# Eight-core hyperbolic attention block: a new order of the stages, and seven passes placed on the other of GpSimd and VectorE

## The chip, the cores and the metric

The kernel runs on the 8 cores of one Trainium2 chip. Each core takes one row of the batch (1024 tokens of 128 channels) and computes the whole layer for it; the cores exchange nothing. The metric is the device time in microseconds of the slowest core. In the profile PE is TensorE, DVE is VectorE, ACT is ScalarE, POOL is GpSimd and SP is the queue that issues the DMAs.

## What is computed

The reference, cut to the parts that matter:

```python
x = x + layernorm(attention(layernorm(x)))
x = x + layernorm(ffn(layernorm(x)))       # 128 -> 512 -> 128, ternary weights, relu

# attention: 16 heads of 8 channels, rotary q and k, causal
# 6 heads: softmax(q k / sqrt(8)) v      6 heads: the same with normalised q and k
# 4 heads, hyperbolic, with curvature c:
tq, tk = sqrt(1/c + sum(q*q)), sqrt(1/c + sum(k*k))
arg = maximum(-c * (q k - tq tk), 1 + 1e-7)
dis = sqrt(1/c) * arccosh(arg)
out = softmax(1 / (1e-6 + dis) + causal) v
```

## The kernel before

**Stages and queues.** The work is cut into some 450 stages. The string `ORDER` lists all of them by name, in one order; `in_order()` turns it into `STAGES`, and each of the five engines walks through `STAGES` and runs its own part of each stage. So `ORDER` sets each engine's queue. An engine never goes past a wait: what is behind it in its queue waits too. Data pass between engines by semaphores.

**Steps.** The attention matrix of a core is computed transposed, in halves (chunks) of 512 queries and blocks of 128 keys. A step `k` is a pair (chunk, key block): steps 0 to 3 are chunk 0, 4 to 11 chunk 1. Steps on the diagonal are narrower: 512, 384, 256 and 128 queries for steps 0 to 3 and 8 to 11, 512 for 4 to 7. One group is four heads. Three ordinary groups go through `fill` (scores into PSUM, exponential on ScalarE into `Pt`) and `pv` (weighted sum on TensorE).

**The hyperbolic group** takes more passes in each step, all on four heads at once, in one of four tiles `Rt[k % 4]` of 128 x 4w floats. With u = arg - 1:

- `hs`: TensorE computes the scores in PSUM, VectorE writes u to SBUF (in `Ut`, or in `early` for even steps).
- `hv`: VectorE writes (u + 2) u to `Rt` (L975).
- `h_ln`, `h_root`: ScalarE logarithm and half exponential (L804, L808), the root; then u is added to it, `add_root` (L462).
- `h_cosh`: ScalarE logarithm (L812), the arccosh; then `distance` (L466), four instructions, one per head.
- `h_lnd`, `h_inv`: ScalarE, the inverse (L816, L820); then `shift` (L473), the subtraction of the maximum in `mB`, and on diagonal steps the mask, always on GpSimd (L1288).
- `h_exp` on ScalarE (L827), `h_pv` on TensorE.

`add_root`, `distance` and `shift` run on GpSimd or on VectorE, by the table `CHOICE`, which has an entry for each step. `hv` of step k waits for `h_pv` of step k - 4, since there are four tiles.

**The maxima.** For softmax each query's largest score is found first: `max` units (TensorE into PSUM, L691, a reduction on VectorE, L1048), then small steps on 8 or 16 numbers per partition: `m_split` (L1095 to L1104) and `mts` for ordinary heads, in set 0 (heads 0 to 3) and set 1, and `hm_u`, `hm_dist`, `hm_split` and `mth` (L1055 to L1082) for the hyperbolic ones. Four `mb` stages copy the hyperbolic maximum from PSUM to `mB` (L1088), per half.

**The banks.** All units but `fill` and the weighted sums go through two PSUM banks `psM` in turn: TensorE may fill the next when the engine that reads it has emptied the one before the last.

**Ends.** At the start q and k are split into three bf16 parts, written to memory and loaded back in another layout (`part`, `load`; bundle 0 is group 2 and the hyperbolic group, bundle 1 groups 0 and 1). At the end the tokens are closed in four pieces of 4, 2, 1 and 1 blocks: `oev`, `ot`, `yT`, `proj`, `c_mid`, `c_norm`, `cT`, `f1`, `f2`, `c_out`.

Of the kernel before, what the change touches and what calls it, by code (L numbers as in the profile page):

```python
# [168 lines left out]


ORDER = """
a_stats*2 fills xT a_norm*2 xT qkv*5 square qkv n_power n_term n_root qkv n_scale qkv split*2 part*2 n_power square
hterm n_scale load n_root load w_abs split n_term split w_tot w_tern part hterm part hs h_ln hs*3 h_root hv max_h
fill*2 max1 max_h*2 hs h_cosh hs max_h h_ln max_h*2 max1*2 hs*2 fill hv hs h_root hs pv max1 max_h hv fill max_h h_ln
max_h load fill h_root hm_root max_h*2 h_cosh max_h hm_u hs hm_dist h_lnd max1 h_ln max1 hv hm_split h_root max_h
h_cosh max0 h_lnd m_split1 h_cosh max0*2 fill h_inv mts1 pv h_lnd mth hs*2 pv hs fill mb*2 fill mb pv mb oev fill
max_h h_lnd max0 fill pv hs h_inv*2 hs pv max_h fill max_h max0 fill ot hs pv max_h pv h_exp fill max_h h_inv max_h
fill hs h_pv oev max_h h_exp fill max_h fill max0 pv fill hv max0 load max0 h_exp h_pv hs max_h h_ln fill h_root hv pv
h_pv max0*2 pv max_h*2 h_ln fill max_h max1 fill max_h h_root max_h fill max_h max0 fill hs h_cosh m_split0 ot pv hs
max1 fill max0 h_exp h_cosh hs fill hs mts0 hv fill max_h*2 h_ln h_lnd pv max_h hs pv hs max_h fill hs*2 h_root fill  # L180
max_h*2 pv max_h*2 fill max_h*2 h_pv h_lnd hm_root max1 pv hm_u oev max1 fill hm_dist hv h_cosh fill max1*2 h_ln
hm_split h_root h_inv pv max1*4 fill mth max1*2 h_inv max1*2 mb m_split1 mb*2 pv oev_h mb h_lnd mts1 h_cosh h_inv
h_lnd pv max0 ot fill hs max0 fill max0*2 pv h_exp hs fill hs*2 fill h_inv hs max0 fill oev h_exp max0 h_pv max0*2
fill hs max0 hv h_exp h_ln pv max0 ot pv max0*2 fill ot_h hs fill h_root hs max0 fill max0*2 h_pv h_exp max0 hv h_ln
yT pv max0 h_pv max0*2 fill h_cosh max0*2 fill h_root max0*2 fill h_lnd max0*2 pv max0 m_split0 fill pv mts0 proj fill
pv h_cosh fill hs c_mid pv*2 hs h_inv oev fill*2 h_pv fill c_norm fill hs pv h_lnd fill cT fill ot f1 h_inv pv hv fill
h_ln fill hv f1*2 h_root fill pv fill f1 pv h_ln h_exp h_cosh pv h_root fill h_exp f2 fill h_pv*2 pv oev_h oev ot_h
h_lnd ot h_cosh h_inv fill yT h_lnd h_exp proj pv h_pv oev h_inv oev_h ot c_mid fill pv h_exp oev ot_h h_pv oev_h ot
c_norm yT ot_h proj yT cT proj f1*2 c_mid cT*2 c_mid c_norm*2 c_out f2 f1*2 c_out f2*2 c_out*2
"""  # L190
# [1152 lines left out]
```

## Time and profile before

| | |
|---|---|
| time, median of 3 runs | 282.23 us (282.17 to 283.98) |
| the profiled execution | 281.55 us |
| its span, core 2, the slowest | 279.8 us |
| spans of the 8 cores | 267.4 to 279.8 us |
| busy: TensorE, VectorE, ScalarE, GpSimd | 184.9, 223.7, 180.2, 159.1 us |

The span runs from a core's first to its last instruction; some 1.8 us of the profiled execution lie outside it. An instruction counts as busy from its start to its end, also when something holds it up on the way.

### The profile page before, as it was taken

The numbers are of one execution on the slowest core, as the hardware profiler recorded it, in microseconds if no ns is written. First come the engines' busy times: TensorE is split into PE (matmuls) and PEld (weight loads), VectorE is DVE, ScalarE is ACT, GpSimd is POOL, SyncE is SP. The second block draws the span as 40 slices with busy tenths as digits, with TensorE's granted clock in tenths as the row PEclk, the third lists the DMA queues.
The fourth block names the chain that finished last, engine by engine and source line by source line (L and its number), as shares of the span: only waits on it lengthen the run. The fifth ranks groups of instructions, "written<-read, shape, count | busy, mean of one in ns | idle before, by whom it ended". The sixth has DMA issues, their size and how long they took to land.

```text
span 279.8 us, 3618 instructions; the slowest of 8 cores (267.4 to 279.8 us)
## 1 busy us (share of the span) xinstructions
PE 184.9 (66%) x1114; PEld 82.6 (30%) x1114; DVE 223.7 (80%) x431; ACT 180.2 (64%) x190; POOL 159.1 (57%) x137
## 2 busy tenths in 40 slices
PE   0385223787479989578768406969485839896883
PEld 0232110432143432142321202223123314263562
DVE  3767842789988899989998998897887796767765
ACT  8433530558599999758799407878393934996141
POOL 9855279069685995845636891233353775136322
PEclk9998555559579999959967755889897977999789
DMA  5031446441004000000000000000000000000011
GB/s 146 30 97 15 123 126 214 132 124 59 0 3 144 28 1 0 2 0 2 2 0 0 1 0 2 0 1 0 2 1 1 3 0 0 0 2 0 1 40 38
DMA packets 6356, 9.39 MB, mean 34 GB/s; under 512 B 886, under 2 KB 5342, under 8 KB 5762
## 3 DMA queue, kind: packets, MB, share of 16 engines
q1 hardware_dynamic: 6338, 9.16, 11.4%
q8 instruction: 10, 0.16, 0.2%
q14 instruction: 8, 0.07, 0.1%
HBM read 6.82 MB, written 2.24 MB: 32 GB/s over the span
## 4 chain that ended last, share of the span: by engine, by line
DVE 45%; PE 29%; issue 8%; DMA 7%; SPq 4%; ACT 3%; POOL 3%; POOLq 0%; DVEq 0%; ACTq 0%
DVE mx L1048 11%; DVE Rt L975 7%; DVE Rt L466 6%; PE psM L691 6%; PE psS L633 5%; PE psO L645 5%; DMA KA<-k_parts 4%; PE psM L620 3%; PE psM L664 2%; DVE xn L952 2%; DMA x<-x 2%; DVE Ut L968 2%; DVE mm L1095 2%; DVE early L968 2%; DVE mres L1099 2%
## 5 line engine op out<-in xcount | busy, mean ns | idle before, releaser
L799 ACT ACTIVATE Pt<-psS 128x1024 f32<-128x1024 f32 (+2 forms) x60 | 55.0, 935 | 24.2 <-PE psS L636 12.7
L1048 DVE TENSOR_REDUCE mx<-psM 128x1 f32<-128x512 f32 (+4 forms) x96 | 59.6, 652 | 8.5 <-PE psM L694 4.7
L691 PE MATMUL psM<-KA,QA 128*128 128x512 bf16 (+3 forms) x120 | 43.3, 394 | 26.0 <-DVE mx L1048 10.9
L473 POOL TENSOR_TENSOR Rt<-Rt,mB 128x2048 f32<-128x2048 f32 (+3 forms) x10 | 40.0, 4012 | 22.6 <-ACT Rt L820 15.7
L633 PE MATMUL psS<-QA,KA 128*128 128x512 bf16 (+3 forms) x144 | 43.2, 376 | 1.5 <-ACT Pt L799 1.4
L466 POOL TENSOR_SCALAR Rt<-Rt,rcv 128x512 f32<-128x512 f32 (+3 forms) x40 | 29.8, 745 | 22.1 <-ACT Rt L812 19.6
L645 PE MATMUL psO<-Pt,V 128*32 128x512 f32 (+3 forms) x288 | 33.3, 533 | 1.5 <-ACT Pt L799 0.7
L462 POOL TENSOR_TENSOR Rt<-Rt,early 128x2048 f32<-128x2048 f32 (+1 forms) x5 | 20.4, 4085 | 24.2 <-ACT Rt L808 24.2
L664 PE MATMUL psM<-QA,KA 128*128 128x512 bf16 (+3 forms) x48 | 17.1, 409 | 24.8 <-DVE mx L1048 15.0
L804 ACT ACTIVATE Rt<-Rt 128x2048 f32<-128x2048 f32 (+3 forms) x12 | 17.8, 1480 | 21.1 <-DVE Rt L975 21.1
L691 PEld LDWEIGHTS psM<-KA,QA 128*128 128x128 bf16 x120 | 12.7, 107 | 60.5 <-DVE mx L1048 31.9
L816 ACT ACTIVATE Rt<-Rt 128x2048 f32<-128x2048 f32 (+3 forms) x12 | 17.8, 1481 | 13.2 <-DVE Rt L466 12.6
L462 POOL TENSOR_TENSOR Rt<-Rt,Ut 128x1536 f32<-128x1536 f32 (+2 forms) x6 | 18.7, 3115 | 11.2 <-ACT Rt L808 11.1
L968 DVE TENSOR_SCALAR early<-psM 128x512 f32<-128x512 f32 x20 | 13.3, 684 | 11.7 <-PE psM L664 11.5
L636 PE MATMUL psS<-kb,identb 128*128 128x128 bf16 x96 | 21.2, 246 | 0.0
L633 PEld LDWEIGHTS psS<-QA,KA 128*128 128x128 bf16 x144 | 15.4, 111 | 18.3 <-issue 8.7
L812 ACT ACTIVATE Rt<-Rt 128x2048 f32<-128x2048 f32 (+3 forms) x12 | 17.7, 1475 | 2.8 <-POOL Rt L462 2.8
L466 DVE TENSOR_SCALAR Rt<-Rt,rcv 128x512 f32<-128x512 f32 (+1 forms) x8 | 16.5, 2124 | 3.2 <-ACT Rt L812 3.2
L694 PE MATMUL psM<-kb,identb 128*128 128x128 bf16 x80 | 18.9, 258 | 0.0
L827 ACT ACTIVATE Rt<-Rt 128x2048 f32<-128x2048 f32 (+3 forms) x12 | 17.8, 1482 | 0.1
L808 ACT ACTIVATE Rt<-Rt 128x2048 f32<-128x2048 f32 (+3 forms) x12 | 17.7, 1479 | 0.0
L820 ACT ACTIVATE Rt<-Rt 128x2048 f32<-128x2048 f32 (+3 forms) x12 | 17.6, 1474 | 0.0
(146 smaller groups left out, 361.2 us busy)
## 6 DMA issues: line engine op xcount, KB each, us to landing
QA<-q_parts SPq DMA_DIRECT2D x12, 192.0 KB
KA<-k_parts SPq DMA_DIRECT2D x12, 192.0 KB
q_parts<-sp SPq DMA_DIRECT2D x2, 384.0 KB, 6.9
...
```

Of the source, the lines that this page charges most:

```text
L462: engine.tensor_tensor(tile(k), tile(k), Ut[k % 2][:, :, 0:span(k)[1]], ALU.add).then_inc(pass_done_by, 1)
L466: last = engine.tensor_scalar(tile(k)[:, h, :], tile(k)[:, h, :], rcv[:, h:h + 1], EPS_HYP, ALU.mult, ALU.add)
L473: engine.tensor_tensor(tile(k), tile(k), mB[:, :, t0 - HALF * c:t0 - HALF * c + w], ALU.subtract).then_inc(sub_done[place("shift", k)], 1)
L633: last = nc.tensor.matmul(o, keys(slot, s), queries(slot, t0, w), start=True, stop=not diag, skip_group_check=True)
L636: last = nc.tensor.matmul(o[:, 0:P], identb, mask_kq, start=False, stop=True, skip_group_check=True)
L645: last = nc.tensor.matmul(psO[32 * h:32 * h + 32, int(g == HYP_GROUP), o:o + w], V[:, s, VW * (G * g + h):VW * (G * g + h) + 32], tile[:, ...
L664: last = nc.tensor.matmul(misc(u)[:, w * h:w * h + w], keys(slot, STEPS[k][1]), queries(slot, t0, w), start=True, stop=True, skip_group_ch ...
L691: last = nc.tensor.matmul(o, queries(s, P * tb, P), KA[:, kh, s, 0:kn], start=True, stop=not diag, skip_group_check=True)
L799: nc.scalar.activation(Pt[:, n % PR, hr[0]:hr[1], 0:w], scores_of(i, hr[1] - hr[0], w), ACT.Exp).then_inc(s_free[i % 2], 1)
L968: nc.vector.tensor_scalar(Ut[k % 2][:, h0:h0 + nh, 0:w], misc(u)[:, 0:nh * w].rearrange("p (h t) -> p h t", h=nh), -1.0, ARG_MIN, ALU.mult ...
L975: nc.vector.scalar_tensor_tensor(Rt[:, k % RR, :, 0:w], u_t, 2.0, u_t, ALU.add, ALU.mult).then_inc(v2_ready, 1)
L1048: nc.vector.tensor_reduce(mx[:, kh, i0:i0 + ns, tb], misc(u)[:, 0:ns * kn].rearrange("p (s k) -> p s k", s=ns), AX.X, ALU.max).then_inc(fr ...
```

## The change

`ORDER` is written anew from the first word to the last: the same stages, in another order. Two of its lines, of 20:

```diff
-max_h*2 pv max_h*2 fill max_h*2 h_pv h_lnd hm_root max1 pv hm_u oev max1 fill hm_dist hv h_cosh fill max1*2 h_ln
-hm_split h_root h_inv pv max1*4 fill mth max1*2 h_inv max1*2 mb m_split1 mb*2 pv oev_h mb h_lnd mts1 h_cosh h_inv
+max_h fill*2 oev max_h*2 h_lnd max_h max0 fill*2 max1*2 hm_root max1 pv hm_u h_cosh max1 hm_dist h_ln hv hm_split
+h_root fill h_lnd max1 fill h_inv max1*3 pv mth hs*2 max1*4 m_split1 mb*2 h_cosh mts1 mb*2 pv h_inv hs h_lnd h_inv
```

In `CHOICE` 1 is VectorE and 0 is GpSimd; the columns are steps 0 to 11. Seven entries change: to VectorE go the addition of step 1, the distances of steps 8 and 9 and the subtraction of step 5, to GpSimd the distance of step 10 and the subtractions of steps 10 and 11.

```diff
 CHOICE = {
-    "add_root": [0, 0, 0, 0, 0, 0, 0, 0, 0, 0, 1, 0],
-    "distance": [0, 0, 0, 0, 0, 0, 0, 1, 0, 0, 1, 0],
-    "shift": [0, 0, 0, 0, 0, 0, 0, 0, 0, 0, 1, 1],
+    "add_root": [0, 1, 0, 0, 0, 0, 0, 0, 0, 0, 1, 0],
+    "distance": [0, 0, 0, 0, 0, 0, 0, 1, 1, 1, 0, 0],
+    "shift": [0, 0, 0, 0, 0, 1, 0, 0, 0, 0, 0, 0],
 }
```

Every subtraction now waits for the last `mb` of its half, not only that of the half's first step. The lines of the kernel move up by one or two.

```diff
@@ on VectorE
-                    if STEPS[u[1]][1] == 0:
-                        evacuated(e, ("mb", STEPS[u[1]][0], N_HYP - 1))
+                    evacuated(e, ("mb", STEPS[u[1]][0], N_HYP - 1))
                     shift(nc.vector, u[1])
@@ on GpSimd
-                    if STEPS[u[1]][1] == 0:
-
-                        evacuated(e, ("mb", STEPS[u[1]][0], N_HYP - 1))
-                        e.nop(nofuse=True)
+                    evacuated(e, ("mb", STEPS[u[1]][0], N_HYP - 1))
+                    e.nop(nofuse=True)
                     shift(nc.gpsimd, u[1])
```

**Place 1: VectorE at the distance of step 7** (L466, L464 after; `mB` is the maximum of chunk 1, and in brackets stand the semaphores for which an instruction waits). Before:

```order
L1088 COPY mB<-psM 128x512 [waits misc_full] x2
L1126 COPY oev<-psO 128x512 [waits hpv_done]
L1088 COPY mB<-psM 128x512 [waits misc_full]
L1109 COPY mT<-psM 6x512 [waits misc_full]
L466 TENSOR_SCALAR Rt<-Rt,rcv 128x512 [waits h_cosh]
L466 TENSOR_SCALAR Rt<-Rt,rcv 128x512 x3
L1048 TENSOR_REDUCE mx<-psM 128x1 [waits misc_full]
L1131 RECIPROCAL den<-psM 128x16 [waits misc_full]
```

After:

```order
L1103 TENSOR_TENSOR msp<-mres,msp 128x2x4 [waits m_step1]
L1087 COPY mB<-psM 128x512 [waits sub_done_pool,misc_full]
L1087 COPY mB<-psM 128x512 [waits misc_full]
L464 TENSOR_SCALAR Rt<-Rt,rcv 128x512 [waits h_cosh]
L464 TENSOR_SCALAR Rt<-Rt,rcv 128x512 x3
L1108 COPY mT<-psM 6x512 [waits misc_full]
L1087 COPY mB<-psM 128x512 [waits misc_full] x2
L471 TENSOR_TENSOR Rt<-Rt,mB 128x2048 [waits misc_free1,score_ready]
L967 TENSOR_SCALAR early<-psM 128x512 [waits misc_full]
L1125 COPY oev<-psO 128x512 [waits hpv_done]
```

The four distance instructions moved from behind the fourth copy of `mB` to between the second and the third, and the subtraction of step 5 now follows the fourth.

**Place 2: GpSimd in the same place** (L462 and L460 the addition, L473 and L471 the subtraction). Before:

```order
L466 TENSOR_SCALAR Rt<-Rt,rcv 128x512 x3
L462 TENSOR_TENSOR Rt<-Rt,Ut 128x2048 [waits r_ready]
L473 TENSOR_TENSOR Rt<-Rt,mB 128x2048 [waits score_ready,misc_free1]
L473 TENSOR_TENSOR Rt<-Rt,mB 128x2048 [waits score_ready] x3
L462 TENSOR_TENSOR Rt<-Rt,early 128x2048 [waits r_ready]
L466 TENSOR_SCALAR Rt<-Rt,rcv 128x512 [waits h_cosh]
L466 TENSOR_SCALAR Rt<-Rt,rcv 128x512 x3
L462 TENSOR_TENSOR Rt<-Rt,Ut 128x4x384 [waits r_ready]
```

After:

```order
L464 TENSOR_SCALAR Rt<-Rt,rcv 128x512 [waits h_cosh]
L464 TENSOR_SCALAR Rt<-Rt,rcv 128x512 x3
L460 TENSOR_TENSOR Rt<-Rt,Ut 128x2048 [waits r_ready]
L471 TENSOR_TENSOR Rt<-Rt,mB 128x2048 [waits score_ready,misc_free1] x3
L460 TENSOR_TENSOR Rt<-Rt,early 128x2048 [waits r_ready]
L460 TENSOR_TENSOR Rt<-Rt,Ut 128x4x384 [waits r_ready]
L1223 TENSOR_TENSOR vare_c<-mv_c,epsln 128x4 [waits ln_aggr_c0]
L1225 TENSOR_TENSOR rstd_c<-vare_c,mhalf 128x4 [waits ln_vare_c0]
```

There are three subtractions (steps 4, 6 and 7) for four, and the distances of steps 8 and 9 between and behind the additions are gone to VectorE.

**Place 3: VectorE between `hv` of step 5 and `m_split` of set 0, chunk 0** (L975 and L974 `hv`, L1095 and L1094 the first step of `m_split`). Before:

```order
L1048 TENSOR_REDUCE mx<-psM 128x2 [waits misc_full]
L975 SCALAR_TENSOR_TENSOR Rt<-Ut 128x2048 [waits misc_free1,hpv_done]
L1048 TENSOR_REDUCE mx<-psM 128x1 [waits misc_full] x10
L968 TENSOR_SCALAR early<-psM 128x512 [waits w_ready_pool,misc_full]
L1095 TENSOR_TENSOR mm<-mx 128x4x4 [waits misc_free0]
L1097 TENSOR_SCALAR msp<-mm 128x4x4 [waits m_step0]
L1099 SCALAR_TENSOR_TENSOR mres<-mm,msp 128x4x4 [waits m_step0]
L1102 CAST msp<-mres 128x4x4 [waits m_step0]
```

After:

```order
L974 SCALAR_TENSOR_TENSOR Rt<-early 128x2048 [waits misc_free1,hpv_done]
L974 SCALAR_TENSOR_TENSOR Rt<-Ut 128x2048 [waits misc_free1,hpv_done]
L1047 TENSOR_REDUCE mx<-psM 128x1 [waits misc_full]
L1130 RECIPROCAL den<-psM 128x16 [waits misc_full]
L1132 TENSOR_TENSOR yn<-psM,den 128x4x32 [waits den_ready0]
L1047 TENSOR_REDUCE mx<-psM 128x1 [waits misc_full] x11
L967 TENSOR_SCALAR early<-psM 128x512 [waits w_ready_vector,w_ready_pool,misc_full]
L967 TENSOR_SCALAR early<-psM 128x512 [waits misc_full] x2
L1047 TENSOR_REDUCE mx<-psM 128x1 [waits misc_full] x3
L967 TENSOR_SCALAR early<-psM 128x512 [waits misc_full]
L1094 TENSOR_TENSOR mm<-mx 128x4x4 [waits misc_free0]
L1096 TENSOR_SCALAR msp<-mm 128x4x4 [waits m_step0]
```

The small steps moved from behind ten maxima and one evacuation of `hs` to behind fifteen maxima and four evacuations. The two `hv` now follow each other.

On the SP queue the six loads of bundle 1, half 0, stood ahead of the three writes of half 1 (q, terms, k), and now stand behind them; all other loads follow at once.

## Rows read from the trace of the kernel before

**Rows 1.** The page: span, busy time of each engine, and part 4 by engine

```profile
span 279.8 us, 3618 instructions; the slowest of 8 cores (267.4 to 279.8 us)
PE 184.9 (66%) x1114; PEld 82.6 (30%) x1114; DVE 223.7 (80%) x431; ACT 180.2 (64%) x190; POOL 159.1 (57%) x137
...
DVE 45%; PE 29%; issue 8%; DMA 7%; SPq 4%; ACT 3%; POOL 3%; POOLq 0%; DVEq 0%; ACTq 0%
```

**Rows 2.** Span and mean granted TensorE clock of each core

```profile
core 2: 279.8 us, clock 0.809
core 3: 269.2 us, clock 0.818
core 4: 267.4 us, clock 0.810
```

**Rows 3.** Timeline of core 2: start, us, instruction [idle before, releaser]

```profile
155.36 14.33 DVE L466 TENSOR_SCALAR Rt<-Rt,rcv 128x512 f32<-128x512 f32 x4
...
155.24 13.78 POOL L473 TENSOR_TENSOR Rt<-Rt,mB 128x2048 f32<-128x2048 f32 x3 [3.41 <-DVE mB L1088]
...
169.73 1.91 ACT L816 ACTIVATE Rt<-Rt 128x2048 f32<-128x2048 f32 x1 [12.60 <-DVE Rt L466]
```

**Rows 4.** Timeline of core 4 at the same place

```profile
155.09 1.65 DVE L466 TENSOR_SCALAR Rt<-Rt,rcv 128x512 f32<-128x512 f32 x4
...
154.97 21.70 POOL L473 TENSOR_TENSOR Rt<-Rt,mB 128x2048 f32<-128x2048 f32 x4 [3.91 <-DVE mB L1088]
```

**Rows 5.** Timeline of core 2, VectorE: long instructions and two clean ones

```profile
71.50 2.26 DVE L1057 TENSOR_SCALAR hm<-hm 128x16 f32<-128x16 f32 x1
...
114.11 4.19 DVE L1095 TENSOR_TENSOR mm<-mx 128x16 f32<-128x16 f32 x1
...
118.33 0.20 DVE L1097 TENSOR_SCALAR msp<-mm 128x16 bf16<-128x16 f32 x1
...
136.58 2.16 DVE L1055 TENSOR_TENSOR hm<-mx 128x16 f32<-128x16 f32 x1
...
182.26 4.26 DVE L975 SCALAR_TENSOR_TENSOR Rt<-early 128x2048 f32<-128x2048 f32 x1
...
194.54 5.21 DVE L975 SCALAR_TENSOR_TENSOR Rt<-Ut 128x1536 f32<-128x1536 f32 x1
...
208.80 3.27 DVE L1099 SCALAR_TENSOR_TENSOR mres<-mm,msp 128x16 f32<-128x16 f32 x1
...
223.70 5.63 DVE L952 TENSOR_SCALAR xn<-x,mv_c,rstd_c 128x128 f32<-128x128 f32 x4 [0.24 <-POOL rstd_c L1227]
...
268.47 1.11 DVE L952 TENSOR_SCALAR xn<-xn,mv_c,rstd_c 128x128 f32<-128x128 f32 x4
```

**Rows 6.** Timeline of core 2, three GpSimd passes

```profile
113.72 4.54 POOL L462 TENSOR_TENSOR Rt<-Rt,Ut 128x2048 f32<-128x2048 f32 x1 [0.89 <-ACT Rt L808]
...
142.58 2.99 POOL L466 TENSOR_SCALAR Rt<-Rt,rcv 128x512 f32<-128x512 f32 x4 [3.88 <-ACT Rt L812]
...
208.58 3.44 POOL L462 TENSOR_TENSOR Rt<-Rt,Ut 128x1536 f32<-128x1536 f32 x1
```

**Rows 7.** Groups by shape, VectorE and GpSimd: busy us, mean ns of one

```profile
L1048 DVE TENSOR_REDUCE mx<-psM 128x1 f32<-128x512 f32 x60 | 39.1, 685 | 3.9 <-PE psM L691 2.5 <-PE psM L694 0.7
L975 DVE SCALAR_TENSOR_TENSOR Rt<-Ut 128x2048 f32<-128x2048 f32 x2 | 4.6, 2282 | 0.0
...
L462 POOL TENSOR_TENSOR Rt<-Rt,Ut 128x1536 f32<-128x1536 f32 x2 | 6.9, 3444 | 0.2
```

**Rows 8.** Timeline of core 2, passes that VectorE has before

```profile
241.43 1.23 DVE L462 TENSOR_TENSOR Rt<-Rt,early 128x1024 f32<-128x1024 f32 x1 [0.62 <-ACT Rt L808]
...
246.52 2.17 DVE L466 TENSOR_SCALAR Rt<-Rt,rcv 128x256 f32<-128x256 f32 x4 [3.20 <-ACT Rt L812]
...
252.75 1.29 DVE L473 TENSOR_TENSOR Rt<-Rt,mB 128x1024 f32<-128x1024 f32 x1
```

**Rows 9.** Timeline of core 2, the first TensorE work on heads of bundle 1

```profile
53.88 0.27 PE L691 MATMUL psM<-KA,QA 128*128 128x128 bf16 x1 [1.47 <-DMA KA<-k_parts]
```

More of the change, by code:

```diff
@@ L171 @@
 ORDER = """
[L172 to L180, printed above, removed]
-max_h*2 pv max_h*2 fill max_h*2 h_pv h_lnd hm_root max1 pv hm_u oev max1 fill hm_dist hv h_cosh fill max1*2 h_ln
@@ L182 @@
-hm_split h_root h_inv pv max1*4 fill mth max1*2 h_inv max1*2 mb m_split1 mb*2 pv oev_h mb h_lnd mts1 h_cosh h_inv
[L183 to L186, printed above, removed]
@@ L187 @@
-h_ln fill hv f1*2 h_root fill pv fill f1 pv h_ln h_exp h_cosh pv h_root fill h_exp f2 fill h_pv*2 pv oev_h oev ot_h
-h_lnd ot h_cosh h_inv fill yT h_lnd h_exp proj pv h_pv oev h_inv oev_h ot c_mid fill pv h_exp oev ot_h h_pv oev_h ot
-c_norm yT ot_h proj yT cT proj f1*2 c_mid cT*2 c_mid c_norm*2 c_out f2 f1*2 c_out f2*2 c_out*2
+a_stats*2 a_norm*2 fills xT qkv*4 n_power square xT n_root qkv*2 n_scale qkv*2 split*2 part*2 w_abs n_term square
+n_term hterm w_tern n_power n_root load n_scale w_tot split*2 part hterm part hs*5 fill*2 hv hs max_h*5 hs h_ln max1*3
@@ new lines @@
+max_h*4 max1 hs h_root hs h_cosh hv h_ln max_h*2 hs hv h_root fill*2 max1 pv h_ln fill hm_u max1 hm_root hm_dist hs
+hm_split h_root h_ln load hv m_split1 pv*2 h_cosh load h_lnd load h_cosh fill max_h mts1 max_h*2 hs*3 fill h_root fill
+mth max0*2 h_lnd*2 h_cosh mb*2 h_inv fill hs fill pv mb*2 h_inv*2 oev max0*2 h_lnd fill*2 pv max_h h_inv max_h pv
+max_h*3 h_exp hs fill ot max_h fill max0 pv*2 hs*2 h_exp max_h*2 fill hs fill oev h_pv hv pv fill hv fill h_pv h_ln
+fill max_h h_root fill pv*2 ot max1 max0 h_ln max0*3 h_root max0*2 fill max0 fill max_h*2 pv h_exp max_h hs*3 h_exp
@@ new lines @@
+max_h*3 fill*2 hs m_split0 h_cosh*2 max1 h_pv*2 mts0 hv pv fill*2 pv hs*2 h_ln max_h*2 pv*2 hs*2 h_root max_h*3 h_lnd
+max_h fill*2 oev max_h*2 h_lnd max_h max0 fill*2 max1*2 hm_root max1 pv hm_u h_cosh max1 hm_dist h_ln hv hm_split
+h_root fill h_lnd max1 fill h_inv max1*3 pv mth hs*2 max1*4 m_split1 mb*2 h_cosh mts1 mb*2 pv h_inv hs h_lnd h_inv
+oev_h ot fill*2 pv oev max0*2 fill max0 pv max0 fill max0*3 pv h_exp*2 ot_h max0 hs fill h_pv fill*2 hv hs*3 h_inv
+h_exp fill max0 h_ln h_root h_exp max0*2 h_pv max0*7 fill hs max0 ot h_ln fill hv pv*2 max0*4 fill max0*2 h_root
@@ L190 @@
+m_split0 yT pv fill*2 mts0 proj h_cosh pv*2 h_cosh h_pv fill*2 pv fill*2 h_lnd fill oev c_mid fill pv hs*2 h_inv hs
+fill*2 c_norm h_lnd hv pv cT fill h_pv ot f1 h_inv h_ln*2 hv f1 h_exp f1*2 h_root*2 pv*2 fill*2 h_cosh f2 h_exp fill*2
+h_cosh h_pv pv h_pv pv h_lnd h_inv oev_h h_lnd oev fill*2 ot ot_h yT pv*2 h_inv oev h_exp*2 proj h_pv oev_h ot ot_h yT
+oev c_mid h_pv oev_h ot ot_h c_norm proj yT cT proj c_mid*2 f1 c_norm*2 f1 f2 cT*2 c_out*2 f1*2 f2*2 c_out*2
 """
@@ L651, in also_evacuated @@
             def also_evacuated(u, v):
+                assert UNIT_AT[v] < UNIT_AT[u]
                 if UNIT_AT[u] % 2 != UNIT_AT[v] % 2:
```

## The prediction

> **What bounds the kernel now.** I read first the spans of all cores, then the page, then VectorE's timeline beside GpSimd's, and last the groups by shape.
>
> No engine is full: VectorE is busy 223.7 of 279.8 us, TensorE 184.9, ScalarE 180.2, GpSimd 159.1, and VectorE holds 45% of the chain that ended last [rows 1]. The reader is to see next that VectorE's 223.7 us are not all work. In core 2 the four distance instructions of step 7 take 14.33 us, and they run beside three subtractions of GpSimd that take 13.78 us [rows 3]. In core 4 the same four instructions take 1.65 us, and there it is GpSimd that is held up: four subtractions take 21.70 us [rows 4], where one takes 4.5. So an instruction of VectorE whose inputs lie in SBUF and a GpSimd pass over SBUF keep each other out, and one of VectorE's four waits for each of the three passes: 14.33 - 1.65 = 12.7 us lost. ScalarE idles 12.60 us behind it [rows 3]. Cores 3 and 4 have spans of 269.2 and 267.4 us, core 2 one of 279.8 [rows 2]: the start of both engines lies 0.12 us apart in both kinds of core, so which one is held out is decided by next to nothing, and the slowest core pays.
>
> The same happens in small. Steps on 16 numbers per partition, which cost 0.2 us when nothing holds them (118.33), take 2.26, 4.19, 2.16 and 3.27 us, the square `hv` of step 8 takes 4.26 us for 2.28, that of step 9 takes 5.21 us for 1.7 (an estimate, three quarters of 2.28), and four normalisations 5.63 us for 1.1 (268.47) [rows 5, 7]. Each ends when a GpSimd pass ends: 114.11 + 4.19 = 118.30 beside 113.72 + 4.54 = 118.26, and 208.80 + 3.27 = 212.07 beside 208.58 + 3.44 = 212.02 [rows 5, 6]. Over their clean costs the seven lose 2.1 + 4.0 + 2.0 + 2.0 + 3.5 + 3.1 + 4.5 = 21.2 us. The maxima, which read PSUM, average 685 ns over 60 and aren't stretched [rows 7].
>
> A rule of the Trainium skill says the same (SBUF — State Buffer, "Who interferes with whom"): VectorE and GpSimd share a pair of ports as an exclusive lock, whoever issues first has it for its whole instruction, and reductions never contend. The trace agrees: the 14.33 us and the 1.65 us are the two issue orders.
>
> **The change, part by part.** Sums are made against the profiled execution, 281.55 us with a span of 279.8; the median of the three timed runs, 282.23, is 0.7 above it.
>
> *Step 7's distance.* It stays on VectorE, but now stands between the second and third copy of `mB` (half 1), and GpSimd's subtractions wait for the fourth copy, which is behind it in VectorE's own queue. No GpSimd subtraction can run beside it. The other pass that could, the addition of step 7, must be done before ScalarE's arccosh, for which the distance waits. So the 12.7 us are gone in every core. What they are worth is read from the cores that escape: the slowest of them is 269.2 against 279.8 [rows 2], so 10.6 us. That is the first term: -10.6, and it is no less than 10 unless another thing is late there.
>
> *Small steps caught.* In the new order `m_split` of set 0, half 0, comes 15 maxima and 4 evacuations after `hv` of step 5, and the additions of steps 4 and 5 are asked for one behind the other; at 0.6 us a piece VectorE is there after some 11.5 us, when the second addition has just ended: the 4.0 us go. `hm_u` of half 1 comes 13 maxima, 4 evacuations and a copy (10.9 us) after `hv` of step 6, while ScalarE takes that step's logarithm and root at once (3.8 us) and GpSimd adds for 4.5, ending near 8.7: the 2.0 go. `hm_u` of half 0 now stands ahead of the root of step 2, and so of GpSimd's addition: the 2.1 go. `hv` of step 9 meets the end of step 8's addition (root right behind logarithm, 3.8 + 4.5 = 8.3 us, against 8.6 of VectorE's work): I take 2.0 of the 3.5. `m_split` of half 1, set 0, starts about when the addition of step 9 does: half, 1.5 of 3.1. The normalisations and `hv` of step 10 stand as before beside the subtractions of steps 8 and 9: nothing. Sum -11.6. What is late next is ScalarE, and GpSimd's own chain.
>
> *New meetings.* Step 5's subtraction goes to VectorE, directly behind the last copy of `mB`, at the moment at which GpSimd starts that of step 4. One of them waits: VectorE up to 4.5 us or not at all. I take the middle, +2.3. `m_split` of set 1, half 1, stands where the addition of step 7 ends: +1.0, between 0 and 4.5.
>
> *The passes moved.* Seven entries of the table change. To VectorE go the addition of step 1 (128x1536: 1.85 us, half as much again as 1.23 for 1024), the distance of step 8 (1.65 as in rows 4), that of step 9 (1.4, between 1.65 and the smaller widths) and the subtraction of step 5 (twice 1.23 = 2.5 at most, 2.28 as the square of that size at least; I take 2.3, as it has the square's shape); away from it go the distance of step 10 (2.17) and the subtractions of steps 10 and 11 (1.29 and some 0.7) [rows 4, 7, 8]. VectorE: 7.2 - 4.1 = +3.1. GpSimd gives up 3.44 + 2.99 + some 2.3 + 4.5 and takes some 5.5 (halves and quarters of the sizes shown, and a little for each start): -7.7 [rows 6, 7]. GpSimd stands idle before most of its passes ([0.89 <-ACT], [3.88 <-ACT] in rows 6), so its relief alone is worth nothing that I can show; VectorE's +3.1 counts in full. Below that it could be worth up to -4 where ScalarE now waits for GpSimd.
>
> For the subtraction of step 5 a rule of the Trainium skill speaks against the move (Perfetto Trace Analysis, "Optimizing Scalar/DVE Operations"): since GpSimd and VectorE share a read port, moving work between them might not help. By it two subtractions on two engines still go one after the other, and only the shorter time of one counts. The trace of before has no such pair to show it directly. The skill's price for such an addition of 2048 is 2293 ns on VectorE against 4497 on GpSimd (GPSIMD Engine Reference, "Elementwise — side-by-side cycle accounting"); with it the sum would be the same.
>
> *VectorE's waits for ScalarE.* Each pass on VectorE is a wait in its queue, with maxima and copies queued behind, on which TensorE waits in turn. The waits that the trace shows are 0.62 us (addition) and 3.20 us (distance) [rows 8]. In the new order I find work ahead of each that covers it but for step 7's, where ScalarE has the logarithm, root, two inversions and arccosh to do: some 0 to 3 us, and I count it in the margin.
>
> *The front.* The loads of bundle 1, half 0, now stand behind the three writes of half 1, and VectorE first needs them 10 of its stages later. Before, TensorE's first work on them was held until 53.88 us by the last load [rows 9]. Three issues of about half a microsecond put them some 1.5 us later, and the new place in the order is later by more: 0, between -2 and +3. ScalarE now does two softmax pieces ahead of step 0's logarithm, 2 us late for that chain, which has slack until the copies of `mB`: 0.
>
> *The tail.* Distances and subtractions of steps 10 and 11 are on GpSimd, in a queue of their own: 5.5 in all against 4.1 on VectorE, but started sooner, as they no longer stand behind VectorE's outputs. 0, between -2 and +3.
>
> Sum: 281.55 - 10.6 - 11.6 + 3.3 + 3.1 = 265.75, and 0.7 for the median: 266.4, so **266 us**. Its own bounds, 261 to 271, are the catches (0 to 4.5 us each) and the front and tail.
>
> **The rivals.**
>
> *Only step 7's loss goes (15%).* Which small step is caught is a matter of a microsecond, and the new order has as many of them; then the 11.6 isn't had and the rest is: 281.55 - 10.6 + 3.1 + 0.7 = 274.8, so 275. For it: the margins above are 1 to 2 us each, after some 100 us of work that I have only added up. Against it: three of the four small steps are moved by more than the length of a pass.
>
> *More is had (18%).* Work alone on VectorE is 223.7 - 12.7 - 21.2 + 3.1 = 192.9; with the 56.1 us of idle time of now and 2.4 outside it, that would be 251. Idle time will grow as ScalarE and TensorE come near; half way from 266: 258. For it: adding up the stages between marks, I find `hv` of step 8 some 5 us ahead of core 4, and catches fewer after it.
>
> *Another loss of step 7's size (5%).* Four distance instructions beside back-to-back passes, now those of steps 8 and 9 on VectorE. Against it: their neighbours are the addition of step 9, which step 9's distance has to wait for anyway, and subtractions that need step 8's. 280.
>
> *Slower (8%).* VectorE's queue now holds five passes for which it may have to wait (additions 1 and 10, distances 7, 8, 9), and a subtraction; before it had three, whose waits were 3.20 and 0.62 us and none. If each now waits for ScalarE, everything behind it is late, TensorE's maxima and softmax pieces too, and these feed ScalarE. The gain of 15.8 is used up at 3.2 us on each of five, and slower by over 1% begins at (15.8 + 2.8) / 5 = 3.7 us each. At 4 us each: 266 + 20 = 286.
>
> **How the numbers follow.** The forecast has 0.52, the rest 0.02. Over 1%, or 2.8 us, is about what a measurement of this kernel can tell from no change. Faster by over 1%: forecast, the 275 case, the 258 case and the rest, 0.87; within 1%: 0.05; slower: 0.08. The range leaves out the slower case, the 280 case and a part of the 258 case: 257 to 275.
>
> **What would show it.** In the profile after: the four distance instructions of step 7 at 1.7 us in all cores, and spans of cores that differ by under 4 us; the small steps of set 0, half 0, and of `hm_u` at 0.2 us; one stretched instruction at the subtractions of steps 4 and 5; four normalisations still near 5.6 us. It is wrong if VectorE shows waits for ScalarE over 3 us before its passes, or if a single instruction group again exceeds its clean cost by over 5 us.

## The result, and the profile after

The new kernel takes 263.38 us (median of 4 runs, 261.26 to 264.41), the old one 282.2: ratio 0.9315, 95% interval 0.9257 to 0.9374. The profiled execution took 264.38 us. In some executions the cores of one die show a lower granted clock and take longer; each ratio below is against the old kernel's own runs of the same session and leaves such executions out, while each median holds all.

The page of the new kernel, slowest core, with part 4 by engine; it answers to [rows 1]:

```profile
span 262.6 us, 3614 instructions; the slowest of 8 cores (255.2 to 262.6 us)
PE 178.7 (68%) x1099; PEld 78.9 (30%) x1114; DVE 195.6 (74%) x435; ACT 180.7 (69%) x190; POOL 152.1 (58%) x133
...
PE 36%; DVE 30%; ACT 9%; DMA 9%; issue 7%; POOL 4%; SPq 4%; POOLq 0%; another core or an unknown queue 0%; DVEq 0%; ACTq 0%
```

VectorE is busy 28 us less, and TensorE leads the chain. Spans of its fastest and slowest core, to [rows 2]:

```profile
core 2: 255.2 us, clock 0.880
...
core 4: 262.6 us, clock 0.851
```

VectorE in core 4, from the distance of step 7 to `hv` of step 10 (start, us, instruction, idle before); it answers to [rows 3, 5]:

```profile
158.28 1.67 DVE L464 TENSOR_SCALAR Rt<-Rt,rcv 128x512 f32<-128x512 f32 x4
...
161.76 2.29 DVE L471 TENSOR_TENSOR Rt<-Rt,mB 128x2048 f32<-128x2048 f32 x1
...
187.34 4.69 DVE L974 SCALAR_TENSOR_TENSOR Rt<-Ut 128x1536 f32<-128x1536 f32 x1
...
196.71 3.41 DVE L1103 TENSOR_TENSOR msp<-mres,msp 128x16 bf16<-128x16 f32 x1
...
204.04 2.96 DVE L464 TENSOR_SCALAR Rt<-Rt,rcv 128x512 f32<-128x512 f32 x8
...
213.60 1.11 DVE L951 TENSOR_SCALAR xn<-x,mv_c,rstd_c 128x128 f32<-128x128 f32 x4
214.63 1.22 DVE L974 SCALAR_TENSOR_TENSOR Rt<-early 128x1024 f32<-128x1024 f32 x1
```

GpSimd beside it, to [rows 6]:

```profile
161.79 11.15 POOL L471 TENSOR_TENSOR Rt<-Rt,mB 128x2048 f32<-128x2048 f32 x2 [6.02 <-DVE mB L1087]
...
185.87 4.54 POOL L460 TENSOR_TENSOR Rt<-Rt,early 128x2048 f32<-128x2048 f32 x1 [1.82 <-ACT Rt L807]
196.61 3.43 POOL L460 TENSOR_TENSOR Rt<-Rt,Ut 128x1536 f32<-128x1536 f32 x1 [6.20 <-ACT Rt L807]
...
215.37 4.89 POOL L471 TENSOR_TENSOR Rt<-Rt,mB 128x2048 f32<-128x2048 f32 x1 [2.84 <-ACT Rt L819]
```

The distance of step 7 takes 1.67 us (1.66 to 1.67 in all cores). The subtraction of step 5 isn't held; GpSimd pays, 11.15 us for two of 4.5. `hv` of step 9 and a small step of `m_split` are still caught, each until GpSimd's addition ends (190.41, 200.04). The normalisations and `hv` of step 10 take 1.11 and 1.22 us, where they took 5.63 [rows 5] and 3.77: GpSimd's subtraction of step 8 now starts behind the normalisations, 0.74 us into `hv`, and it is GpSimd that pays (4.89 us for 4.5).

**Where the time went.** From VectorE's timeline in each core I take five starts and ends that every core has, and mean the differences over the eight cores, in us. "Last" is the end of VectorE's last instruction.

| stretch | old | old_d7_ahead | new | new_old_table | new_sub5_back | new_front_hv9 |
|---|---|---|---|---|---|---|
| start to first `hs` | 47.1 | 47.4 | 48.2 | 47.7 | 48.0 | 47.2 |
| to `hv` of step 4 | 53.2 | 53.1 | 54.3 | 55.6 | 54.4 | 53.0 |
| to the end of the last `mB` | 54.6 | 56.6 | 54.3 | 54.1 | 54.2 | 54.1 |
| to `hv` of step 8 | 22.1 | 12.5 | 13.4 | 12.9 | 13.1 | 13.4 |
| to the normalisations | 41.0 | 40.1 | 38.8 | 38.5 | 37.7 | 37.9 |
| to the last | 55.0 | 54.7 | 47.1 | 48.9 | 46.8 | 47.1 |

The 22.1 of the old kernel is a mean of 13.9 (three cores) and 27.1 (five). From old to new the stretches give +2.2 at the front (the first two), -0.3, -8.7, -2.1 and -7.9, together -16.8. The last is one that I had put at 0. The time goes by the slowest core, and between the slowest of old and new (cores 2 and 4) the same stretches give +5.4, +1.1, -13.7, -2.9 and -7.1, together -17.2: step 7's place counts for more there, and the front takes more back.

### The profile page after: what moved, and what is told of

It reads as the page before. It is cut to its first block, busy times and chain, and to the rows that moved or that the text cites. A ratio compares the mean times of both kernels' runs of the same rounds, so it can differ in the third digit from the quotient of the medians.

```text
span 262.6 us, 3614 instructions; the slowest of 8 cores (255.2 to 262.6 us)
## 1 busy us (share of the span) xinstructions
PE 178.7 (68%) x1099; PEld 78.9 (30%) x1114; DVE 195.6 (74%) x435; ACT 180.7 (69%) x190; POOL 152.1 (58%) x133
## 4 chain that ended last, share of the span: by engine, by line
PE 36%; DVE 30%; ACT 9%; DMA 9%; issue 7%; POOL 4%; SPq 4%; POOLq 0%; another core or an unknown queue 0%; DVEq 0%; ACTq 0%
DVE mx L1047 10%; PE psO L643 8%; PE psS L631 5%; DMA KA<-k_parts 5%; PE psM L690 5%; DVE Rt L974 4%; PE psM L746 3%; PE psM L618 3%; PE psM L671 3%; PE psM L737 2%; ACT Pt L798 2%; DMA x<-x 2%; PE psM L663 2%; PE psM L693 2%; DVE Ut L967 2%
## 5 line engine op out<-in xcount | busy, mean ns | idle before, releaser
L1047 DVE TENSOR_REDUCE mx<-psM 128x1 f32<-128x512 f32 (+3 forms) x96 | 59.0, 653 | 11.2 <-PE psM L693 6.6
L690 PE MATMUL psM<-KA,QA 128*128 128x512 bf16 (+3 forms) x111 | 37.3, 367 | 21.8 <-DVE mx L1047 12.1
L471 POOL TENSOR_TENSOR Rt<-Rt,mB 128x2048 f32<-128x2048 f32 (+3 forms) x11 | 39.3, 3580 | 16.3 <-ACT Rt L819 9.4
L631 PE MATMUL psS<-QA,KA 128*128 128x512 bf16 (+3 forms) x141 | 38.8, 358 | 2.1 <-ACT Pt L798 1.6
L460 POOL TENSOR_TENSOR Rt<-Rt,early 128x2048 f32<-128x2048 f32 (+1 forms) x5 | 20.4, 4087 | 25.7 <-ACT Rt L807 25.6
L464 POOL TENSOR_SCALAR Rt<-Rt,rcv 128x512 f32<-128x512 f32 (+3 forms) x36 | 23.0, 638 | 16.7 <-ACT Rt L811 14.4
L643 PE MATMUL psO<-Pt,V 128*32 128x512 f32 (+3 forms) x288 | 31.5, 531 | 0.3 <-ACT Pt L798 0.3
L663 PE MATMUL psM<-QA,KA 128*128 128x512 bf16 (+3 forms) x45 | 15.2, 390 | 15.4 <-DMA KA<-terms 8.7
L460 POOL TENSOR_TENSOR Rt<-Rt,Ut 128x512 f32<-128x512 f32 (+2 forms) x5 | 16.0, 3194 | 7.8 <-ACT Rt L807 7.6
L631 PEld LDWEIGHTS psS<-QA,KA 128*128 128x128 bf16 x144 | 14.0, 104 | 21.7 <-issue 12.3
L634 PE MATMUL psS<-kb,identb 128*128 128x128 bf16 x96 | 19.3, 235 | 0.0
L1223 POOL TENSOR_TENSOR vare_c<-mv_c,epsln 128x1 f32<-128x1 f32 (+2 forms) x12 | 2.5, 210 | 21.6 <-DVE mv_c L946 21.6
```

The source lines that it names most:

```text
L460: engine.tensor_tensor(tile(k), tile(k), Ut[k % 2][:, :, 0:span(k)[1]], ALU.add).then_inc(pass_done_by, 1)
L464: last = engine.tensor_scalar(tile(k)[:, h, :], tile(k)[:, h, :], rcv[:, h:h + 1], EPS_HYP, ALU.mult, ALU.add)
L471: engine.tensor_tensor(tile(k), tile(k), mB[:, :, t0 - HALF * c:t0 - HALF * c + w], ALU.subtract).then_inc(sub_done[place("shift", k)], 1)
L631: last = nc.tensor.matmul(o, keys(slot, s), queries(slot, t0, w), start=True, stop=not diag, skip_group_check=True)
L634: last = nc.tensor.matmul(o[:, 0:P], identb, mask_kq, start=False, stop=True, skip_group_check=True)
L643: last = nc.tensor.matmul(psO[32 * h:32 * h + 32, int(g == HYP_GROUP), o:o + w], V[:, s, VW * (G * g + h):VW * (G * g + h) + 32], tile[:, ...
```

## The experiments

### Step 7's distance, moved in the old kernel

```diff
-... mb m_split1 mb*2 pv oev_h mb h_lnd mts1 h_cosh h_inv
+... mb m_split1 mb*2 pv oev_h h_lnd mts1 h_cosh mb h_inv
```

> The kernel before with one edit: the fourth copy of mB of half 1 moved behind the distance of step 7 (and behind mts of set 1). Theory (the sum's first term): the four distance instructions take 1.7 us in all eight cores, since GpSimd's subtractions wait for that copy; spans of all cores 267 to 271, the time 270 to 273 against 282, ratio about 0.96. Rival (the loss is absorbed, as ScalarE and GpSimd would wait somewhere else): 277 or more. Rival from what the new kernel's cores show (a spread of over 5 us that begins in the first 100 us): the spans still differ by over 4 us.

Measured: 270.18 us, ratio 0.9517 (0.9463 to 0.9572); spans 264.1 to 269.0. The slowest core's distance:

```profile
154.50 1.67 DVE L466 TENSOR_SCALAR Rt<-Rt,rcv 128x512 f32<-128x512 f32 x4
```

One stage put back behind three others brings 12.8 us against its own runs of before, 10.8 in profiled spans (279.8 to 269.0). The first term holds. The spans still differ by 4.9 us with this race gone, as that rival said, but not where it said: `hv` of step 4 starts within 2.7 us in all cores, and from there to the last they differ by 3.7.

### The same place, undone in the new kernel

```diff
-... m_split1 mb*2 h_cosh mts1 mb*2 pv h_inv ...
+... m_split1 mb*2 mts1 mb*2 h_cosh pv h_inv ...
```

> The new kernel with the distance of step 7 put back behind the fourth copy of mB, so that it meets GpSimd's subtraction of step 4 again; nothing else changes. Theory (step 7's loss is a matter of this one place, in the new order too): VectorE waits for at least one pass in some cores (the four distance instructions 6 us or more), and the time rises by 4.5 to 13 us over the new kernel's 263, to 268 to 276. Rival (VectorE, asking first, wins in the slowest core, or ScalarE has other work to do meanwhile): 262 to 265.

Measured: 268.12 us, ratio 0.9465 (0.942 to 0.9509), so 4.7 us above the new kernel. Core 0, VectorE and then GpSimd (each core shows 5.91 or 5.92):

```profile
157.16 5.91 DVE L464 TENSOR_SCALAR Rt<-Rt,rcv 128x512 f32<-128x512 f32 x4
163.00 2.28 DVE L471 TENSOR_TENSOR Rt<-Rt,mB 128x2048 f32<-128x2048 f32 x1
...
157.38 4.62 POOL L471 TENSOR_TENSOR Rt<-Rt,mB 128x2048 f32<-128x2048 f32 x1 [4.72 <-DVE mB L1087]
```

VectorE started 0.2 us earlier and was held all the same. The form of those four shows where, with the shortest, median and longest in ns:

```profile
L464 DVE TENSOR_SCALAR Rt<-Rt,rcv x4: 474/476/4731, 157.2 to 162.6; 128x512 f32<-128x512 f32 x4
```

In order of time they take 477, 4731, 474 and 474 ns: the first goes through, GpSimd's pass comes in behind it, and the second waits for its end. In the old kernel it is otherwise, as the first of the four in its core 2 and GpSimd's first pass in its core 4 show:

```profile
155.36 4.67 DVE L466 TENSOR_SCALAR Rt<-Rt,rcv 128x512 f32<-128x512 f32 x1
```

```profile
154.97 6.16 POOL L473 TENSOR_TENSOR Rt<-Rt,mB 128x2048 f32<-128x2048 f32 x1 [3.91 <-DVE mB L1088]
```

In core 2 already the first is held: the four take 4673, 4712, 4712 and 473 ns, one wait for each of the three subtractions that stood ready. In core 4 all four go through at 0.47 us each, and GpSimd's pass waits out the whole group. GpSimd's start is recorded first in every core. It lies 0.113 to 0.114 us ahead of VectorE's in the three cores where VectorE goes through (3, 4 and 7), and 0.117 to 0.134 us ahead in the five where it is held. So a difference of some 3 ns goes with 12.7 us. Why GpSimd gets in behind the first instruction in new_d7_behind, and not in core 4 of the old kernel, isn't shown.

### The table without the order

```diff
-    "add_root": [0, 0, 0, 0, 0, 0, 0, 0, 0, 0, 1, 0],
-    "distance": [0, 0, 0, 0, 0, 0, 0, 1, 0, 0, 1, 0],
-    "shift": [0, 0, 0, 0, 0, 0, 0, 0, 0, 0, 1, 1],
+    "add_root": [0, 1, 0, 0, 0, 0, 0, 0, 0, 0, 1, 0],
+    "distance": [0, 0, 0, 0, 0, 0, 0, 1, 1, 1, 0, 0],
+    "shift": [0, 0, 0, 0, 0, 0, 0, 0, 0, 0, 0, 0],
```

> The kernel before with its old order and the new table, but for the subtraction of step 5, which stays on GpSimd (in the old order VectorE would wait for itself there). Theory (the order makes the gain, the table costs some us by itself): step 7's 14 us stay in most cores, and VectorE has 5 us more work; 281 to 287. Rival (the table is what relieves GpSimd's chain, and the order only goes with it): under 278.

Measured: 294.09 us, ratio 1.0359 (1.0293 to 1.0425): worse than either theory. The stretch from the first `hs` to `hv` of step 4 grew from 53.2 to 59.3 us. Core 4, the addition of step 1, and further down the distance of step 8:

```profile
67.46 1.76 DVE L462 TENSOR_TENSOR Rt<-Rt,Ut 128x1536 f32<-128x1536 f32 x1 [3.02 <-ACT Rt L808]
...
212.31 1.68 DVE L466 TENSOR_SCALAR Rt<-Rt,rcv 128x512 f32<-128x512 f32 x4 [3.23 <-ACT Rt L812]
```

VectorE waits for ScalarE with maxima and copies queued behind it, 3.02 us at the addition in all eight cores; no other moved pass lies in that stretch. This is the mechanism of the slower rival, and it is real: in the new order the same addition has work ahead of it and no wait. The slowest core's span is 11.9 us above that of the old kernel: 6.3 in that stretch, 3.1 between `hv` of step 8 and the normalisations, and 2.0 behind them.

### The order without the table

```diff
-    "add_root": [0, 1, 0, 0, 0, 0, 0, 0, 0, 0, 1, 0],
-    "distance": [0, 0, 0, 0, 0, 0, 0, 1, 1, 1, 0, 0],
-    "shift": [0, 0, 0, 0, 0, 1, 0, 0, 0, 0, 0, 0],
+    "add_root": [0, 0, 0, 0, 0, 0, 0, 0, 0, 0, 1, 0],
+    "distance": [0, 0, 0, 0, 0, 0, 0, 1, 0, 0, 1, 0],
+    "shift": [0, 0, 0, 0, 0, 0, 0, 0, 0, 0, 1, 1],
```

> The new order with the old table. Theory (the table's entries are worth 3.1 us of VectorE's time, and otherwise little): between 260 and 267, against 263 for the new kernel. Rival (order and table only work together: distances of steps 8 and 9 on GpSimd hold up its chain and meet VectorE's hv of step 9 and m_split): over 269.

Measured: 264.88 us, ratio 0.9333 (0.9284 to 0.9383). The intervals of this and the new kernel lie over each other: the seven moved passes together are worth 0.5 us by the ratios, which can't be told from nothing. The table above shows 1.7 us gained behind the normalisations, where GpSimd took three passes, and 0.9 us lost between the last `mB` and the normalisations.

### One entry: the subtraction of step 5

```diff
-    "shift": [0, 0, 0, 0, 0, 1, 0, 0, 0, 0, 0, 0],
+    "shift": [0, 0, 0, 0, 0, 0, 0, 0, 0, 0, 0, 0],
```

> The new kernel with the subtraction of step 5 back on GpSimd. Theory (VectorE wins the race for step 5's subtraction and pays 2.3 us, GpSimd 2.0, so the move is worth next to nothing): 261 to 265. Rival 1 (the exponential of step 5 and its weighted sum, which hv of step 9 waits for, come 4.5 us later): 266 to 269. Rival 2 (VectorE is the bound there, the move costs its full 2.3 us): 260 to 261.

Measured: 262.65 us, ratio 0.927 (0.9198 to 0.9343). Not to be told from the new kernel. Over the cores' means, `hv` of step 4 to the last is 151.8 us against 153.7, so if the entry does anything, it costs 1.9. The Trainium skill (Perfetto Trace Analysis, "Optimizing Scalar/DVE Operations") says that moving work between GpSimd and VectorE might not help, as they share a port. The rows at 161.76 and 161.79 agree: 2.29 us on VectorE made GpSimd's two passes 11.15 us long in place of some 9.05, 2.1 more.

### The normalisations, caught again in the new kernel

Only ScalarE's queue changes: the first half of step 8's inverse (`h_lnd`) comes two softmax pieces earlier, the second (`h_inv`) one. The expectation says one and three.

```diff
-... h_pv fill*2 pv fill*2 h_lnd fill oev c_mid fill pv hs*2 h_inv hs ...
+... h_pv fill*2 h_lnd pv fill*2 fill oev c_mid h_inv fill pv hs*2 hs ...
```

> The new kernel with ScalarE's two halves of step 8's inverse one and three softmax pieces earlier, so that GpSimd's subtraction of step 8 is ready when VectorE normalises; VectorE's, GpSimd's and TensorE's orders stay. Theory (the last fifth gained 7.9 us because these catches are gone there): the four normalisations take 3.5 to 5.6 us in place of 1.1, hv of step 10 behind them 1.2 or more, and the time rises by 2 to 5 us over 263. Rival (the last fifth's gain is from something else, and step 8's earlier inverse helps its own chain): 261 to 264.

Measured: 273.38 us, ratio 0.9635 (0.9574 to 0.9695), 10.0 us above the new kernel (9.0 by the ratios), twice the theory's upper end. Core 3, VectorE:

```profile
214.09 1.29 DVE L967 TENSOR_SCALAR early<-psM 128x512 f32<-128x512 f32 x2 [3.27 <-PE psM L663]
...
215.96 3.60 DVE L951 TENSOR_SCALAR xn<-x,mv_c,rstd_c 128x128 f32<-128x128 f32 x4
...
223.91 3.43 DVE L974 SCALAR_TENSOR_TENSOR Rt<-Ut 128x512 f32<-128x512 f32 x1
```

The edit has a cost of its own: TensorE comes later with the scores of step 10, and the stretch from `hv` of step 8 to the normalisations grows by 2.6 us. But behind them 7.7 us are lost (54.9 against 47.1), from a catch of 2.5. One catch brings the next: `hv` of step 11 is caught too.

### The normalisations, set free in the old kernel

In the old kernel the meeting is fixed. Its core 2, GpSimd and then ScalarE:

```profile
222.66 1.01 POOL L1227 TENSOR_TENSOR rstd_c<-vare_c,mhalf 128x4 f32<-128x4 f32 x1
223.63 4.52 POOL L473 TENSOR_TENSOR Rt<-Rt,mB 128x2048 f32<-128x2048 f32 x1
...
218.40 1.91 ACT L820 ACTIVATE Rt<-Rt 128x2048 f32<-128x2048 f32 x1
```

ScalarE's inverse of step 8 is done at 220.31, but ahead of the subtraction in GpSimd's queue stands `rstd_c`, for which the normalisations wait too. Its end lets both go at once (223.63 and 223.70), and the normalisations take 5.6 us in all eight cores. So, on top of old_d7_ahead, ScalarE's second half of step 8's inverse goes behind `c_norm`.

```diff
-... hs h_inv oev fill*2 h_pv fill c_norm fill hs ...
+... hs oev fill*2 h_pv fill c_norm h_inv fill hs ...
```

> The kernel of old_d7_ahead with one more edit: ScalarE's second half of step 8's inverse behind c_norm of piece 0, so that GpSimd's subtraction of step 8 starts after the normalisations. Theory: the normalisations take 1.1 us in place of 5.6, and the time falls from 270 by 2 to 5 us, to 265 to 268. Rival (what follows in the tail waits for step 8's subtraction, now later): 269 to 272.

Measured: 271.37 us, ratio 0.9577 (0.9502 to 0.9652). By the slowest core nothing is gained. The cores tell another story:

```profile
core 0: 260.0 us, clock 0.836
core 1: 269.5 us, clock 0.806
...
core 3: 268.1 us, clock 0.824
...
core 5: 267.3 us, clock 0.817
...
core 7: 259.4 us, clock 0.830
```

The other three (2, 4 and 6) lie between 259.9 and 261.2: five cores are below the new kernel's slowest span, 262.6, and three are far above it. Core 0, VectorE and GpSimd, and then core 1:

```profile
210.45 1.11 DVE L952 TENSOR_SCALAR xn<-x,mv_c,rstd_c 128x128 f32<-128x128 f32 x4 [0.24 <-POOL rstd_c L1227]
...
215.53 2.12 DVE L975 SCALAR_TENSOR_TENSOR Rt<-early 128x1024 f32<-128x1024 f32 x1
...
212.02 4.54 POOL L473 TENSOR_TENSOR Rt<-Rt,mB 128x2048 f32<-128x2048 f32 x1 [1.61 <-ACT Rt L820]
```

```profile
211.78 5.39 DVE L952 TENSOR_SCALAR xn<-x,mv_c,rstd_c 128x128 f32<-128x128 f32 x4 [0.24 <-POOL rstd_c L1227]
...
222.52 3.77 DVE L975 SCALAR_TENSOR_TENSOR Rt<-early 128x1024 f32<-128x1024 f32 x1
...
212.58 4.50 POOL L473 TENSOR_TENSOR Rt<-Rt,mB 128x2048 f32<-128x2048 f32 x1 [0.83 <-ACT Rt L820]
...
217.32 1.08 PE L620 MATMUL psM<-kc,xn 128*128 128x128 f32 x4 [4.02 <-DVE xn L952]
219.29 1.02 ACT L799 ACTIVATE Pt<-psS 128x1024 f32<-128x1024 f32 x1 [3.59 <-PE psS L633]
```

In core 0 the four normalisations end at 211.56, 0.46 us before GpSimd asks. In core 1 they begin 0.8 us before it asks and aren't done; the fourth is held for 4.6 us. That alone is 4.3 us, and what follows doubles it: TensorE idles 4.02 us for them, ScalarE 3.59 us for TensorE, and `hv` of step 10 is caught behind the next subtraction. From the normalisations to the last, caught cores take 55.4 to 55.8 us, free ones 47.6 to 48.7, in one and the same kernel. So this meeting is worth some 8 us. The edit turned a certain meeting into a race: in each of the five runs one to three cores have spans of 267 us or more, the others 262.6 or less, and the slowest core pays. With both meetings gone, and nothing else of the new order, a core needs 259.4 to 261.2 us, 260.2 in the mean; the new kernel's eight have 258.1.

### The front

Two kernels: the six loads of bundle 1, half 0, ahead of the three writes of half 1 on the SP queue; and all stages before the first `hs` in the old order.

```diff
@@ new_loads_ahead
-... n_power n_root load n_scale w_tot ...
+... n_power n_root load*2 n_scale w_tot ...
@@ new_old_front
-a_stats*2 a_norm*2 fills xT qkv*4 n_power square xT n_root qkv*2 n_scale qkv*2 split*2 part*2 ...
+a_stats*2 fills xT a_norm*2 xT qkv*5 square qkv n_power n_term n_root qkv n_scale qkv split*2 part*2 ...
```

> The new kernel with the six loads of bundle 1, half 0, ahead of the three writes of half 1 in SP's queue, as before; no other engine's order changes. Theory (the front lost 2 to 5 us because TensorE waits until 60.8 us for these loads): the first TensorE work on bundle 1 comes at 57 to 58.5 us without a wait for a DMA, and the time falls by 1 to 3 us, to 260 to 262. Rival (the two microseconds by which the first writes of q leave later are what counts, and these stay): within 1 us of 263.

> The new kernel with the stages ahead of the first hs in the old order (the loads of bundle 1 too). Theory: the write of q_parts leaves at 29.4 to 30.2 us in all cores, hv of step 4 comes at 99 to 101 us in place of 99 to 106, and the time falls by 2 to 4 us, to 259 to 261. Rival (the old front fits the old middle only, or what the slowest core loses at the front is given back before the tail): within 1 us of 263 or above.

Measured: 261.54 us, ratio 0.9234 (0.9188 to 0.928), and 261.1 us, ratio 0.9179 (0.9129 to 0.9229). The slowest core of the new kernel waits for the loads as this row of TensorE shows, and four other cores for 0.5 to 2.7 us:

```profile
60.77 0.26 PE L690 MATMUL psM<-KA,QA 128*128 128x128 bf16 x1 [2.97 <-DMA KA<-k_parts]
```

With the loads ahead no core waits there, but the mean start of `hv` of step 4 stays (102.5 against 102.4). In most of its cores TensorE is at the lower of its two clock levels (1.2 GHz) for longer: from 84 to 90 us the granted clock is 0.75 in the mean over the cores, and 0.88 in the new kernel. From 78 to 84 and 84 to 90 us, core 7 of new_loads_ahead and core 5 of the new kernel (the last three numbers are the granted clock, the DMA share and GB/s):

```profile
78.00:84.00 6.00, 5.34 (x26) 2.52 (x26) 3.91 (x10) 5.99 (x7) 5.29 (x10) 0.54 0.02 5
84.00:90.00 6.00, 5.24 (x26) 1.84 (x25) 4.03 (x7) 5.33 (x6) 1.88 (x5) 0.60 0.00 0
```

```profile
78.00:84.00 6.00, 5.38 (x27) 2.47 (x26) 4.02 (x10) 5.96 (x7) 5.25 (x9) 0.57 0.01 2
84.00:90.00 6.00, 5.12 (x50) 2.72 (x50) 5.24 (x9) 6.00 (x7) 3.31 (x5) 1.00 0.01 3
```

The whole old front brings the mean start of that `hv` from 102.4 to 100.0 us, and the writes leave at 29.5 to 30.6 us in all cores, where five of the new kernel's leave at 31.6 to 32.1. So the front costs 2.4 us: 0.9 us show at the first `hs`, the other 1.5 between it and that `hv`. Which of its stages does it wasn't tried. The clock goes with the second part. In nine kernels with the new order in that stretch (all but new_old_table), 42 of 72 cores have a granted clock of 0.95 or more from 84 to 90 us, and take 52.9 us from the first `hs` to `hv` of step 4 in the mean; the 30 with less take 54.1 to 58.6, 55.7 in the mean. With the old front seven cores of eight are among the first, in new_loads_ahead two. Which is cause and which effect isn't shown.

### `hv` of step 9 out of GpSimd's way, and the pieces together

```diff
-... ot h_ln fill hv pv*2 max0*4 fill ...
+... ot h_ln fill pv*2 max0*4 hv fill ...
```

> The new kernel with hv of step 9 behind four more maxima, which reach VectorE while GpSimd adds for step 8. Theory (a pass caught by GpSimd costs VectorE its wait, and VectorE is the bound there): hv takes 1.8 us in place of 4.7, m_split of set 0, half 1, comes ahead of GpSimd's next addition and takes 1.0 us in place of 4.2, and the time falls by 2 to 5 us, to 258 to 261. Rival (ScalarE's chain sets the pace there, as hv of step 9 ends at the same time as before): within 1 us of 263.

Measured: 260.88 us, ratio 0.9194 (0.915 to 0.9237). Both catches are gone in every core. Core 6:

```profile
189.17 2.52 DVE L1047 TENSOR_REDUCE mx<-psM 128x1 f32<-128x512 f32 x4 [2.14 <-PE psM L690]
191.61 1.75 DVE L974 SCALAR_TENSOR_TENSOR Rt<-Ut 128x1536 f32<-128x1536 f32 x1
...
195.49 0.23 DVE L1103 TENSOR_TENSOR msp<-mres,msp 128x16 bf16<-128x16 f32 x1
```

Over `hv` and the five small steps VectorE saves 6.2 us (4.70 to 1.75, 4.23 to 0.99). From `hv` of step 8 to the normalisations only 1.2 of them are had; VectorE now idles 2.14 us for TensorE ahead of `hv`. The time is 2.5 us below the new kernel's; from `hv` of step 4 to the last it is 1.3 in the mean, and the rest isn't explained by the edit.

> The new kernel with the old front and hv of step 9 behind four more maxima, both edits that ran alone (261.1 and 260.9). Theory (they act in different stretches, so their gains add: 2.4 us up to hv of step 4, 1.3 behind it): 258 to 260. Rival (each was within the spread of the cores' fronts): 261 to 263.

> The same with the subtraction of step 5 back on GpSimd as well (alone 262.7, with 1.9 us less from hv of step 4 to the end in the mean over the cores). Theory (its gain adds too): 1 to 2 us below new_front_hv9, 257 to 259. Rival (its gain was that hv of step 9 is caught for less, which the later hv has already): the same as new_front_hv9 within 0.5 us.

Measured: 259.06 us, ratio 0.9136 (0.9092 to 0.918), and 259.92 us, ratio 0.9139 (0.9071 to 0.9207). The first, the new kernel with the old front and the later `hv`, is the fastest here and beats the new kernel (the intervals are apart). The subtraction's entry adds nothing to it; that rival held.

## Why the prediction was right, and which of its steps missed

266 us was forecast, 263.4 measured, and the likeliest case's own range, 261 to 271, held it. The mechanism, VectorE and GpSimd keeping each other out, is the one that the runs show; the sum came near by luck, because its errors cancel: a meeting of 8 us was put at nothing, and small catches were credited with 11.6 us that brought a fraction.

*Step 7's distance, -10.6.* Right: 1.7 us in all cores, and the one edit alone moves the slowest profiled span by 10.8. "One of VectorE's four waits for each of the three passes" is what core 2 shows (4673, 4712, 4712 ns). That 14.33 and 1.65 us are "the two issue orders" can't be read off the recorded starts, GpSimd's being first in both; what parts them is whether it is 0.114 or 0.117 us ahead.

*Small steps caught, -11.6.* As instructions, the three that I took in full are at 0.17 us. As time they were mis-sized. Between `hv` of step 4 and the last `mB` VectorE lost 6.0 us less to them, with 1.0 us of new catches at `hv` of steps 4 and 5, and the stretch is 0.3 us shorter, or 2.0 without the distance of step 7, which has moved into it. Of the 2.0 for `hv` of step 9 came 0.5, of the 1.5 for `m_split` of half 1 nothing (3.41 us, where 3.27 stood in [rows 5]); `hv` of step 8, which I hadn't counted, is free (2.29 for 4.26).

*"The normalisations and `hv` of step 10 stand as before: nothing".* This is the step that failed. I compared VectorE's order with GpSimd's and found it unchanged. But GpSimd's subtraction needs ScalarE's inverse. In the old order that was long done, and the end of `rstd_c` let both engines go at once; now it stands behind more softmax pieces, and the subtraction starts 1.8 us after the normalisations begin, when they are done. That is 4.5 + 2.5 us on VectorE, and the last stretch is 7.9 us shorter. The two runs that move ScalarE's inverse show that this meeting is worth some 8 us.

*New meetings, +3.3.* VectorE waited at neither, in any core: 0 on VectorE. At the first GpSimd waited instead, 6.65 us for a pass of 4.5.

*The moved passes, +3.1.* Not seen. With the old table the new order takes 264.88 us, so they are worth nothing that could be told.

*VectorE's waits, 0 to 3.* None over 1.5 us before these passes. The slower rival's mechanism appears where the table meets the old order, 294 us.

*The front, 0, between -2 and +3.* It costs 2.4 us in the mean; in the slowest core `hv` of step 4 comes at 106.10 against 100.68. The clean spread of "under 4 us" missed for the same reason: spans differ by 7.4 us, and from that `hv` to the last the cores agree within 1.5 us.

*The tail, 0.* Its passes were right, its meetings weren't (above).

Of the rivals, "only step 7's loss goes" (275) was nearest in mechanism for the middle; it missed that a second large meeting was hidden in the rows at 223.70 and 234.7.
